# Norm weights moved from the weight matrices to the activations, and the front fed by pairs of tiles

## The edit

No weight matrix is scaled any more. The attention norm weight becomes a per-partition scale of ACT's copies of turned x, the MLP norm weight one of the copies of turned n (three on ACT, one on DVE), and the head norm weight a scalar of the product with the inverse root (normed). The matrices are loaded straight into the layout in which PE reads them, Wq and Wk in runs of 16 numbers, the mixed gate and up columns by five more transfers. The factor 16 ** -0.5 on q goes away and the epsilon of the head norm grows 16-fold instead. Chunk 0 is turned and copied in two pairs of tiles, the first values of pair 0 come ahead of the turning of pair 1, and all gates come ahead of the values of chunk 1. ACT, not DVE, copies the turned decay weights, and clears the second half of the score buffer later; DVE finishes the cumulative-sum matrix dsum after the scaling of x instead of before it.

```diff
-        def xT_ps(c):
-            return bank(c % 2)
+        def xT_ps(c, t=0):
+
+            return bank(3 if c == 0 and t >= TB else c % 2)
...
-            sp.dma_start(w_in[:, 0:DK], Wq).then_inc(attn_w_in, 16)
-            sp.dma_start(w_in[:, DK:2 * DK], Wk).then_inc(attn_w_in, 16)
+            sp.dma_start(w_qk[:, :, 0, :], Wq.rearrange("p (h d) -> p h d", d=HD)).then_inc(qk_w_in, 16)
+            sp.dma_start(w_qk[:, :, 1, :], Wk.rearrange("p (h d) -> p h d", d=HD)).then_inc(qk_w_in, 16)
...
+            g_rest, u_rest = W_gate[:, IB:I], W_up[:, IB:IB + HP]
+            sp.dma_start(w_mix[:, 0, 0:half], g_rest[:, HP:IR]).then_inc(mlp_w_in, 16)
+            sp.dma_start(w_mix[:, 0, half:IR], g_rest[:, 0:HP]).then_inc(mlp_w_in, 16)
+            sp.dma_start(w_mix[:, 0, IR:P], u_rest).then_inc(mlp_w_in, 16)
+            sp.dma_start(w_mix[:, 1, 0:HP], u_rest).then_inc(mlp_w_in, 16)
+            sp.dma_start(w_mix[:, 1, HP:P], g_rest).then_inc(mlp_w_in, 16)
...
-                pe.wait_ge(S["xh_dve"], c + (1 if c == 0 else 2))
+                pe.wait_ge(S["xh_dve"], c + 2)
                 if c >= 2:
-                    pe.wait_ge(S["xT_ok"], c - 1)
+                    pe.wait_ge(S["xT_ok"], c)
                 for t in range(TC):
-                    if c == 0 and t == TB:
-                        keep_busy(1, half)
-                        pe.wait_ge(S["xh_dve"], 2)
-                        pe.wait_ge(S["xh_act"], 1)
                     ins = pe.transpose(xT_ps(c)[:, cols(t)], xh[:, c * TC + t, :], ident[:, :])
                 ins.then_inc(S["xT_pe"], 1)
 
+            def turn_x0(a):
+                pe.wait_ge(S["xh_dve"], a + 1)
+                for t in range(a * TB, (a + 1) * TB):
+                    ins = pe.transpose(xT_ps(0, t)[:, cols(t)], xh[:, t, :], ident[:, :])
+                ins.then_inc(S["xT_pe"], 1)
+
             def project_g(c):
                 if c == 0:
-                    pe.wait_ge(S["w_g_ok"], 1)
-                pe.wait_ge(S["xT_ok"], c + 1)
+                    pe.wait_ge(g_w_in, 16)
+                pe.wait_ge(S["xT_ok"], c + 2)
                 if c >= 2:
                     pe.wait_ge(S["gs_ok"], c - 1)
                 pe.matmul(g_ps(c), w_g[:, :], xT[:, c, :], start=True, stop=True).then_inc(S["g_pe"], 1)
 
-            def project_vz(c):
-                if c == 0:
-                    pe.wait_ge(S["w_v_ok"], 1)
+            def project_vz(c, a=0, z=TC):
+                if c == 0:
+                    pe.wait_ge(v_w_in, 16)
                     pe.wait_ge(S["w_z_ok"], 1)
-                pe.wait_ge(S["xT_ok"], c + 1)
+
+                    pe.wait_ge(S["xT_ok"], 1 + a // TB)
+                else:
+                    pe.wait_ge(S["xT_ok"], c + 2)
                 if c >= 2:
                     pe.wait_ge(S["zb_ok"], c - 1)
                     pe.wait_ge(S["v_ok"], c - 1)
-                for t in range(TC):
+                for t in range(a, z):
                     ins = pe.matmul(vz_ps(c)[:, t // TB, t % TB, :], xT[:, c, cols(t)], w_vz[:, :],
                                     start=True, stop=True)
-                ins.then_inc(S["vz_pe"], 1)
+                if z == TC:
+                    ins.then_inc(S["vz_pe"], 1)
...
-                w = w_gu[:, j * P:(j + 1) * P] if j < 2 else w_mix[:, (c % 2) * P:(c % 2 + 1) * P]
+                w = gu_in[:, j * P:(j + 1) * P] if j < 2 else w_mix[:, c % 2, :]
...
             pe.transpose(bank(6)[0:R, 0:P], gk1_in[:, :], ident[:, :]).then_inc(S["gk1T_ps"], 1)
-            keep_busy(3)
-            turn_x(0)
+            keep_busy(1)
             pe.wait_ge(S["gk1T_ok"], 1)
             pe.wait_ge(gk2_w_in, 16)
             pe.matmul(bank(6)[:, 0:DK], gk1T[:, :], gk2_in[:, :], start=True, stop=True).then_inc(S["gkw_ps"], 1)
             keep_busy(1)
+            turn_x0(0)
+            keep_busy(2, half)
+            project_vz(0, 0, 1)
+            turn_x0(1)
+            project_vz(0, 1, TB)
             project_g(0)
             turn_x(1)
-            project_vz(0)
+            project_vz(0, TB, TC)
+            project_g(1)
             turn_x(2)
-            project_g(1)
             turn_x(3)
             project_g(2)
             project_g(3)
...
-            act.dma_start(w_in[:, 2 * DK + DV:2 * DK + 2 * DV], Wg).then_inc(vg_w_in, 16)
-            act.dma_start(w_in[:, 2 * DK:2 * DK + DV], Wv).then_inc(vg_w_in, 16)
+            def zero_att(q):
+                act.activation(att[:, q, 0:HD2, :].rearrange("p h (t u) -> p (h t) u", u=P),
+                               busy[:, :].unsqueeze(1).to_broadcast([P, HD2 * TC, P]), ACT.Copy)\
+                    .then_inc(S["att_zero"], 1)
+
             act.wait_ge(S["warm_ok"], 1)
-            for q in range(2):
-                ins = act.activation(att[:, q, 0:HD2, :].rearrange("p h (t u) -> p (h t) u", u=P),
-                                     busy[:, :].unsqueeze(1).to_broadcast([P, HD2 * TC, P]), ACT.Copy)
-            ins.then_inc(S["att_zero"], 1)
-
-            def scale_x():
-                act.wait_ge(S["xrs_ok"], 2)
-                for i in range(TC - 1, TC):
-                    ins = act.activation(xh[:, i, :], xs[:, i, :], ACT.Copy, scale=x_rs[:, i:i + 1])
-                ins.then_inc(S["xh_act"], 1)
+            zero_att(0)
+            act.dma_start(w_vz[:, 0:DV], Wv).then_inc(v_w_in, 16)
+            act.dma_start(w_g[:, :], Wg).then_inc(g_w_in, 16)
+
+
+            def copy_xT0(a):
+                act.wait_ge(S["xT_pe"], a + 1)
+                act.activation(xT[:, 0, halves(a)], xT_ps(0, a * TB)[:, halves(a)], ACT.Copy, scale=anw[:, 0:1])\
+                    .then_inc(S["xT_ok"], 1)
 
             def copy_xT(c):
-                act.wait_ge(S["xT_pe"], c + 1)
-                act.activation(xT[:, c, :], xT_ps(c), ACT.Copy).then_inc(S["xT_ok"], 1)
+                act.wait_ge(S["xT_pe"], c + 2)
+                act.activation(xT[:, c, :], xT_ps(c), ACT.Copy, scale=anw[:, 0:1]).then_inc(S["xT_ok"], 1)
...
-                act.activation(o_rs[:, c % 2, :], ssq_ps, ACT.Ln, bias=eps[:, :], scale=1.0 / E)\
+                act.activation(o_rs[:, c % 2, :], ssq_ps, ACT.Ln, bias=eps_o[:, :], scale=1.0 / E)\
...
-                act.activation(nT[:, c, :], nT_ps(c), ACT.Copy).then_inc(S["nT_ok"], 1)
+                if c == 0:
+                    act.wait_ge(mnw_in, 16)
+                act.activation(nT[:, c, :], nT_ps(c), ACT.Copy, scale=mnw[:, 0:1]).then_inc(S["nT_ok"], 1)
...
-            scale_x()
+            act.wait_ge(S["gk1T_ps"], 1)
+            act.activation(gk1T[:, :], bank(6)[0:R, 0:P], ACT.Copy).then_inc(S["gk1T_ok"], 1)
+            act.wait_ge(S["gkw_ps"], 1)
+            act.activation(w_vz[:, DV:VZ], bank(6)[:, 0:DK], ACT.Copy).then_inc(S["w_z_ok"], 1)
             act.wait_ge(anw_in, 16)
-            act.wait_ge(vg_w_in, 32)
-            act.activation(w_g[:, :], w_in[:, 2 * DK + DV:2 * DK + 2 * DV], ACT.Copy, scale=anw[:, 0:1])\
-                .then_inc(S["w_g_ok"], 1)
-            copy_xT(0)
-            act.activation(w_vz[:, 0:DV], w_in[:, 2 * DK:2 * DK + DV], ACT.Copy, scale=anw[:, 0:1])\
-                .then_inc(S["w_v_ok"], 1)
+            copy_xT0(0)
+            copy_xT0(1)
+            copy_xT(1)
             silu_g(0)
-            copy_xT(1)
+            silu_g(1)
             copy_xT(2)
-            silu_g(1)
             copy_xT(3)
             silu_g(2)
             silu_g(3)
...
             decays(2)
+            zero_att(1)
             decays(3)
...
+            def z_negative(c):
                 dve.wait_ge(S["zb_ok"], c + 1)
                 dve.scalar_tensor_tensor(out=z_na[:, c], in0=zb[:, c], scalar=-1.0, in1=zb[:, c],
                                          op0=ALU.mult, op1=ALU.min).then_inc(S["zna_ok"], 1)
...
-                dve.tensor_tensor(og[:, c % 2, :], og[:, c % 2, :], o_rs[:, c % 2, :], ALU.mult)\
-                    .then_inc(S["og_ok"], 1)
+                if c == 0:
+                    dve.wait_ge(gnw_in, 16 * H)
+                dve.scalar_tensor_tensor(out=og[:, c % 2, :], in0=og[:, c % 2, :], scalar=gnw[:, 0:1],
+                                         in1=o_rs[:, c % 2, :], op0=ALU.mult, op1=ALU.mult).then_inc(S["og_ok"], 1)
...
-            def prepare_o():
-                dve.wait_ge(wo_w_in, 16 * (1 + H))
-                dve.tensor_scalar(w_o[:, :], wo_in[:, :], gnw[:, 0:1], None, ALU.mult).then_inc(S["w_o_ok"], 1)
-
-            def prepare_mlp():
-                dve.wait_ge(mlp_w_in, 48)
-                g_in, u_in, m = gu_in[:, IB:I], gu_in[:, I + IB:2 * I], mnw[:, 0:1]
-                dve.tensor_scalar(w_gu[:, :].rearrange("p (a i) -> p a i", a=2),
-                                  gu_in[:, :].rearrange("p (a i) -> p a i", a=2)[:, :, 0:IB], m, None, ALU.mult)
-                for even, odd, src in ((0, P + half, g_in[:, HP:IR]), (half, P + HP, g_in[:, 0:HP]),
-                                       (IR, P, u_in[:, 0:HP])):
```

(105 more changed lines are left out.)

## What the kernel has to compute

```
def _rms(x, w):
    return x * rsqrt(mean(x * x, -1) + 1e-6) * w
h = _rms(x, attn_norm_w)
q, k, v = h @ Wq, h @ Wk, h @ Wv
glog = log_sigmoid(h @ Wgk1 @ Wgk2 + bgk2) / 16
o = gla_chunk(q, k, v, glog)            # q is scaled by 16 ** -0.5
g_out = h @ Wg
o = _rms(o, gnorm_w) * silu(g_out)      # by head of 32
x2 = o @ Wo + x
n = _rms(x2, mlp_norm_w)
x = layernorm(x + x2 + (silu(n @ W_gate) * (n @ W_up)) @ W_down)
out = layernorm(x + binary_ffn(x))
```

## The kernel as it stood

| what | value |
|---|---|
| time, median of 3 runs | 110.43 us (110.22 to 110.5) |
| the profiled execution, its own time | 110.14 us |
| the profiled execution, its span | 108.4 us |
| PE busy | 102.9 us (95%) |
| DVE busy | 78.9 us (73%) |
| ACT busy | 64.5 us (60%) |
| POOL busy | 43.2 us (40%) |
| granted PE clock | 1.0 of full |
| PE's share of the chain that ended last | 93% |

### Profiler output for the unedited kernel

How to read it: one execution, slowest core, us unless ns; L and a number is a source line. 1 busy time by engine, 2 the same in 40 slices (tenths; PEclk the granted TensorE clock), 3 DMA queues, 4 the chain that set the end, 5 groups by cost and what they waited for, 6 DMA issues and landing times.

```text
span 108.4 us, 2360 instructions
## 1 busy us (share of the span) xinstructions
PE 102.9 (95%) x807; PEld 79.0 (73%) x807; DVE 78.9 (73%) x277; ACT 64.5 (60%) x126; POOL 43.2 (40%) x79
## 2 busy tenths in 40 slices
PE   5999999999999999999999999999999999999940
PEld 5966589676868787855486667467689999999930
DVE  2989919999587787649856964796888575656891
ACT  4754688873375797879652361427486657555350
POOL 6666040005050517401999455046046553030570
PEclk9999999999999999999999999999999999999999
DMA  2965440002202000000000000000000000303015
GB/s 56 279 178 182 119 113 19 0 2 46 45 10 45 7 6 0 0 6 0 0 3 0 0 3 6 0 0 0 0 0 0 0 0 6 97 0 97 0 35 161
DMA packets 7659, 4.12 MB, mean 38 GB/s; under 512 B 1888, under 2 KB 7200, under 8 KB 7648
## 3 DMA queue, kind: packets, MB, share of 16 engines
q1 hardware_dynamic: 6896, 3.77, 12.7%
q10 hardware_dynamic: 752, 0.21, 0.8%
HBM read 2.54 MB, written 1.05 MB: 33 GB/s over the span
## 4 chain that ended last, share of the span: by engine, by line
PE 93%; DVE 3%; issue 1%; POOLq 1%; POOL 0%; DVEq 0%
PE banks L608 10%; PE banks L647 10%; PE banks L573 10%; PE banks L581 6%; PE banks L423 5%; PE banks L671 5%; PE banks L480 4%; PE banks L503 4%; PE banks L439 4%; PE banks L412 4%; PE banks L633 3%; PE banks L635 3%; PE banks L531 3%; PE banks L451 3%; PE banks L521 3%; PE banks L403 2%
## 5 line engine op out<-in xcount | busy, mean ns | idle before, releaser
L903 ACT ACTIVATE hid<-banks,b_col,alpha 128x512 f32<-128x512 f32 x16 | 12.2, 776 | 7.6 <-PE banks L635 7.6
L332 POOL TENSOR_SCALAR_AFFINE_SELECT att<-att 128x256 f32<-128x256 f32 x16 | 6.1, 408 | 21.7 <-ACT att L823 21.7
L647 PEld LDWEIGHTS banks<-bin2T,hid 128*128 128x128 f32 x96 | 12.4, 191 | 0.9
L647 PE MATMUL banks<-bin2T,hid 128*128 128x128 f32 x96 | 12.6, 275 | 0.0
L608 PEld LDWEIGHTS banks<-w_down,act_T 128*128 128x128 f32 x64 | 8.2, 191 | 4.1 <-issue 4.0
L384 POOL TENSOR_TENSOR ln_rs<-ln_ve,minus_half 128x1 f32<-128x1 f32 (+1 forms) x7 | 5.3, 754 | 11.9 <-DVE ln_ve L1273 11.8
L868 ACT ACTIVATE gate_s<-banks 128x512 f32<-128x512 f32 x8 | 4.7, 596 | 8.2 <-PE banks L573 8.2
L380 POOL TENSOR_TENSOR k_up<-qk,b_row 128x128 f32<-128x128 f32 x16 | 7.0, 467 | 5.4 <-DVE qk L1245 5.4
L608 PE MATMUL banks<-w_down,act_T 128*128 128x128 f32 x64 | 8.6, 278 | 0.0
L573 PE MATMUL banks<-nT,w_gu 128*128 128x512 f32 x16 | 8.2, 593 | 0.0
L581 PE MATMUL banks<-nT,w_gu 128*128 128x512 f32 x16 | 8.2, 592 | 0.0
(11 more groups left out here) (157 smaller groups left out, 257.0 us busy)
## 6 DMA issues: line engine op xcount, KB each, us to landing
xs<-_attn_hidden_states_dram SPq DMA_DIRECT2D x8, 128.0 KB, 3.1
out_dram<-xh SPq DMA_DIRECT2D x3, 256.0 KB, 2.3
w_in<-in_L_ffn_w_dram SPq DMA_DIRECT2D x2, 256.0 KB, 3.2
k_up<-qk SPq DMA_DIRECT2D x12, 32.0 KB, 2.0
out_dram<-xh SPq DMA_DIRECT2D x3, 64.0 KB, 2.2
gu_in<-in_L_attn_W_gate_dram SPq DMA_DIRECT2D x1, 176.0 KB, 3.3
gu_in<-in_L_attn_W_up_dram SPq DMA_DIRECT2D x1, 176.0 KB, 3.3
w_down<-in_L_attn_W_down_dram SPq DMA_DIRECT2D x2, 64.0 KB, 2.9
```

Source lines behind the costliest of these rows:

```text
L332: ins = pool.affine_select(out=part, in_=part, compare_op=ALU.is_ge, fill=0.0, base=0, pattern=[[0, TB], [1, P]], channel_multiplier=-1)
L647: ins = pe.matmul(ffn_ps(c, t), hid[:, n % 4, cols(t)], bin2T[:, j, :], start=(j == 0 and t == 0), stop=(j == NF - 1), skip_group_check=True)
L903: act.activation(hid[:, n % 4, :], hid_ps[n % 3], ACT.Gelu, bias=b1_col[:, j:j + 1], scale=alpha1[:, j:j + 1]).then_inc(S["hid_ok"], 1)
```

## On the chip

Run time stayed within half a per cent, up by 0.46%.

The changed kernel took 110.81 us (median of 20 executions) against 110.39 us of the kernel before (20): slower, by a ratio of 1.0046 (95% interval 1.0028 to 1.0064). The profiled execution took 110.58 us, with a span of 108.8 us.

A forecast was written before the change was run, and what follows sets the result against it. The prediction took PE to bound the kernel from 7.83 us nearly to the end, so an earlier front carries through: 110.43 - 0.85 = 109.6 us, range 108.9 to 110.2 us, with chances faster 0.81, same 0.12, slower 0.07.

The forecast's parts named there:

- PE bounds, and a shift of the front carries to the end: Whole kernel: PE bounds from its first real product at 7.83 us nearly to the end; getting through gates and values earlier counts.
- In the front PE waits for scaled x: Front, before gates and values: PE was said to wait for x scaled by DVE, which starts on it at 3.88 us.
- the values of chunk 3 end near 17.7 us: End of the front on PE: values of chunk 3 expected near 17.7 instead of 18.54 us.
- one wait on ACT's order, 0.3 us: ACT in the front: its new order (copy, two gates, copy) holds the gates of chunk 2 for about 0.3 us.
- Scaled x comes earlier by 0.9 us: DVE in the front: last scaled chunk, done at 11.84 us before, comes about 0.9 us earlier.
- the start on x earlier: DVE in the front: with dsum moved back, it starts on x an estimated 0.3 to 0.5 us earlier.
- PE's first real values: PE in the front: starts real values by an estimated 6.6 us instead of products of zeros.
- bought nothing behind the front, as forecast: Behind the front: matrix scalings taken from DVE and ACT buy nothing, since PE never waited for them there.
- The first logs keep their slack: Decay of chunk 0: its logs, ready at 18.10 us, move with the gates, so their slack of 0.4 us stays.
- The other side: Front and attention masks: half copies, ACT's order and late logs make the kernel slower, 110.8 us; chance of slower 0.07.
- the 1.2 us of waiting: PE under the slower case: half copies, ACT's order and late logs make it wait 1.2 us more than the front gains.
- the late logs: Last logs moved behind the masks: expected to fit in slack, but named as part of the way to a slower kernel.

## Afterwards

### Why the prediction was wrong

Forecast were 109.6 us, faster; measured were 110.81 against 110.39 us, slower, ratio 1.0046 (1.0028 to 1.0064).

**The main cause is the order of work on PE.** PE took its products in the order of its list, and the change put the turning of the second pair of tiles (pair 1) behind the first values, which wait for ACT's copy of the first pair (pair 0). So two trips from PE over ACT and back came one behind the other: pair 0 turned at 5.91 us, copied 6.24 to 6.72, values from 6.85, only then pair 1 turned at 7.42, copied 7.67 to 8.15, gates from 8.29. Scaled x for pair 1 had been ready at 6.57 us. Two further kernels show what that place costs. Both have the moved weights, and both have more products of zeros before 6 us, so that PE's products in front of the first gates keep their full rate. With the changed order such a kernel took 110.77 us, and with pair 1 turned ahead of the first values 110.10 us; the first decays moved from 19.09 to 18.52 us. That one place is worth more than the whole loss.

**PE bounds, and a shift of the front carries to the end: right.** Nine kernels were traced, the kernel before, the changed one and seven variants. In each, the time of the traced execution less the start of its first decays is 91.54 to 91.60 us, with the first decays anywhere from 18.17 to 20.53 us. So everything that told these executions apart happened before the first decays.

**In the front PE waits for scaled x, so earlier x means earlier gates and values, and the values of chunk 3 end near 17.7 us: this is the step that failed; they ended at 19.02.** Its first half is not what the trace of the kernel before shows. PE's list of waits names none for x there, and the longest idle moment in front of a turning is 0.08 us. PE worked through its list, products of zeros included, and began each turning 0.06 to 0.36 us after its x had been scaled. Chunk 1, for example, was scaled at 7.93 + 0.87 = 8.80 us and turned at 8.93, and chunk 3 was scaled at 11.84 us and turned at 12.20:

```profile
7.93 0.87 DVE L1014 TENSOR_SCALAR xh<-xs,x_rs 128x128 f32<-128x128 f32 x4 [0.27 <-POOL x_rs L321]
...
8.93 0.59 PE banks L403 x4
...
12.20 0.44 PE banks L403 x4
```

So quicker x could pay only by as much as PE's list itself got shorter, by real work in place of zeros; in the kernel with pair 1 turned first the last chunk was scaled at 11.05 us, and the first gates still started at 7.82. The second half counted one wait on ACT's order, 0.3 us (0.39 measured), and did not follow PE's new list through the copies. Two more waits stand in it, ahead of the first values (0.33 us) and of the first gates (0.33 us), and the gates of chunk 1 wait a little for the copy of chunk 1 (it ends at 10.56 us), because only half of the values of chunk 0 are left to fill that time. The 0.65 us of values that are done early were lost again around the waits for the later copies (0.12 and 0.39 us of idle PE in front of the gates of chunks 1 and 2, and 1.14 instead of 0.86 us for the gates of chunk 1 after it): from the first gates to the values of chunk 1 both kernels took the same time, 6.67 us before (7.83 to 14.50) and 6.69 after (8.29 to 14.98), with less work in it after.

**Scaled x comes earlier by 0.9 us: right, 0.79 measured** (11.05 instead of 11.84 us for the last chunk), with the start on x earlier by 0.28 us where 0.3 to 0.5 were estimated. PE's first real values came at 6.85 us where 6.6 were estimated.

**A gain was to be had, and was waited away.** With pair 1 first and, besides, chunk 2 turned ahead of the gates of chunk 1 and copied ahead of their gate function, the kernel took 109.55 us, a ratio of 0.9932 (0.9912 to 0.9951) to the kernel before, with no wait of PE for ACT left. In its trace the first gates start later than in the kernel before (8.04 against 7.83 us); what is shorter is the way from there to the values of chunk 1, 6.08 us against 6.67, by about as much as the values of pair 0 that PE now does before the first gates. The early x serves this order (chunk 2 is turned at 10.23 us, and the kernel before had it scaled only at 10.62), but no run shows how much of the gain is its own.

**The moved weights show no cost once the copies are off PE's chain; in the changed kernel their share is open.** The best kernel has all of them in place and no ACT in its chain before the first decays, and behind the first decays the kernels keep step. But a copy of 512 columns with a scale by partition (one factor for each of the 128 partitions) takes 0.687 us instead of 0.597, and in the changed kernel four scaled copies, two of them of half that width, stand in the chain. By an estimate from these rows that is up to 4 x 0.09 = 0.36 us, which the order exposes. The kernel with the scale left out ran at half rate in its traced execution and took 110.45 to 112.02 us, so it does not settle this. The 2.7 us of DVE work that went away bought nothing behind the front, as forecast, since PE never waited for it.

**The first logs keep their slack: right.** The logarithms that the first decays read were ready 0.44 us before the values ended, both before (18.10 and 18.54) and after (18.58 and 19.02).

**The other side was named with the right time and half of the right reason.** The prediction's way to a slower kernel gave 110.8 us, through half copies, ACT's order and late logs behind the masks of the attention. Its 110.8 comes out only if the 1.2 us of waiting are set against the whole gain, 110.43 - 0.85 + 1.2; read as 1.2 us more than the gain they would give 111.6, so that the time was met is partly luck. The waits for the half copies and for ACT's order were there (0.33, 0.33 and 0.39 us). The place of the second turning in PE's list, the main cause, was not named, and the late logs had no part: from the first decays on the two kernels keep step.

### What to carry to other kernels

When a producer gets quicker, first see whether its consumer waits for it at all, and then walk the consumer's instruction list with the new times, in its own order: an instruction that could run now may be stuck behind one that waits for another engine. Before splitting a stage into halves, put both halves' first steps ahead of the first step that needs a return trip, and check that between each turning and the product that reads its copy stands at least that trip's worth of other work (here 0.64 us for a pair of tiles, 7.65 to 8.29, and 0.76 us for a chunk, 9.84 to 10.60). Work taken from an engine off the chain is worth nothing until the order lets the chain use it.

### What the runs showed of the hardware

PE's products in the front did not keep one rate. With the changed kernel's few products of zeros, the profiled executions of three variants (pair 1 turned first; chunk 2 copied ahead of the gate function of chunk 1; copies unscaled) show the products from 5.1 to about 9.5 us at up to twice their time (0.72 us for a product of zeros instead of 0.42), while PE was busy without a gap from 1.10 us to beyond 9 us and the record of the granted clock says 1.00 there; only in the variant with turnings, gates and values in the order of the kernel before does it say 0.50, the lower level (1.2 GHz), from 8.5 to 11 us, after 1.07 us of idle PE in 3.5 us. With two products of zeros more before 6 us, the kernel with the changed order stayed within 110.65 to 110.88 us (five executions) and the one with pair 1 first within 110.04 to 110.6 (twelve). But of four executions of the best variant (109.55 us), filled too, one still took 111.39, and of seventeen of the kernel before, measured beside the filled ones, one took 113.63; the changed kernel took 111.93 us or longer in eight of twenty. None of these long ones was traced. That this filling helps to keep the rate up fits these numbers; but it came with a move of the decay-weight product to a later place, and what exactly brings the rate down stays open. The Trainium skill, "TensorE: Matmul & The Clock Gate", section "Seeing it yourself", warns that the records of the clock gate have been seen to be unreliable on this chip; the doubled products beside a recorded 1.00 agree with that.

A scale by partition cost ACT the same time at both widths that were traced: 0.687 us against 0.597 for 512 columns, and 0.474 against 0.383 for 256, the unscaled one in the kernel that leaves the scale out; both are 0.09 us. The Trainium skill, "ScalarE: Activation LUTs", section "What ACT_TABLE_LOAD costs", says that each operand read by partition adds about 93 ns; the traces agree.
